# Window attention over 1024 tokens: the value product over two key tiles in every second step, the other products moved behind the transposes, their results read later

## The edit

The value product is made in steps 10, 12, 14, ..., over two key tiles each time, instead of one key tile in every step. The other products come behind the transposes of their step, not ahead of them, and most have moved to odd steps (TURN_STEPS); steps 2 and 26 hold one too. ScalarE reads the bank at the end of a step. VectorE reads it one step later, behind that step's copy. The order of `w`/`y`, `q`/`var` and `r`/`v` in the list has changed, and the second half of a window's result is stored behind the restacking of q.

```diff
-GRID_TURNS = [("var", 0, -1, 0), ("y", 0, -1, 0), ("w", 0, 1, 0), ("w", 1, 1, 0), ("k", 0, 1, 0),
+GRID_TURNS = [("var", 0, -1, 0), ("w", 0, 1, 0), ("y", 0, -1, 0), ("w", 1, 1, 0), ("k", 0, 1, 0),
               ("k", 1, 1, 0), ("r", 1, -1, 0), ("pj", 1, -1, 0), ("cz", 1, -1, 0), ("q", 0, 1, 0),
-              ("var", 1, -1, 0), ("y", 1, -1, 0), ("q", 1, 1, 0), ("v", 0, 1, 0), ("v", 1, 1, 0),
-              ("r", 0, 0, 0), ("pj", 0, 0, 0), ("cz", 0, 0, 0)]
-TURN_STEPS = [1, 2, 3, 4, 6, 9, 10, 12, 14, 17, 18, 19, 20, 21, 24, 26, 27, 31]
+              ("q", 1, 1, 0), ("var", 1, -1, 0), ("y", 1, -1, 0), ("v", 0, 1, 0), ("r", 0, 0, 0),
+              ("v", 1, 1, 0), ("pj", 0, 0, 0), ("cz", 0, 0, 0)]
+TURN_STEPS = [1, 2, 3, 5, 7, 9, 11, 13, 15, 17, 19, 21, 23, 25, 26, 27, 29, 31]
+KT_RUN = 2
...
@@ sync: body
-                if there(w - 1, NWIN):
-                    store(w - 1, 1)
                 if there(w + 1, NWIN):
                     sp.wait_ge(taken["q"], count(w + 1, 1))
                     restack(sp, qstack[1 - p], qh, ql, slice(0, GT), Q_COPIES, q_stacked)
+                if there(w - 1, NWIN):
+                    store(w - 1, 1)
...
@@ tensor: body
+                    if there(v, NWIN):
+                        turn_half(v, u, 0, b)
+                        turn_half(v, u, 1, b)
                     for n, kind, half, at in turns_at(w, s):
                         product(w, p, n, kind, half, at)
-                    if there(v, NWIN):
-                        turn_half(v, u, 0, b)
-                    if there(v, NWIN):
-                        turn_half(v, u, 1, b)
-                    step = value_step(w, s)
+                    step = value_step(w, s) if (s - LAG) % KT_RUN == 0 else None
                     if step:
-                        v, g, kt = step
+                        v, g, first = step
...
-                        for h in range(NH):
-                            mm = t.matmul(o_ps[HD * h:HD * (h + 1), col:col + QG * P],
-                                          vals[pv][:, kt, HD * h:HD * (h + 1)], probs_t[g % 2][:, h, kt, :],
-                                          start=(kt == 0), stop=(kt == QT - 1))
-                        if kt == QT - 1:
+                        for kt in range(first, first + KT_RUN):
+                            for h in range(NH):
+                                mm = t.matmul(o_ps[HD * h:HD * (h + 1), col:col + QG * P],
+                                              vals[pv][:, kt, HD * h:HD * (h + 1)], probs_t[g % 2][:, h, kt, :],
+                                              start=(kt == 0), stop=(kt == QT - 1))
+                        if first + KT_RUN == QT:
                             mm.then_inc(group_done, 1)
...
@@ scalar: body
-                    for _, kind, half, at in turns_at(w, s):
-                        read_bank(kind, half, at, p)
...
                         a.activation(probs[:, b, :], score[:, b, :], ACT.Exp, bias=row_min[:, b:b + 1], scale=-1.0,
                                      accum_out=row_sum[:, p, s:s + 1]).then_inc(exp_done, 1)
+                    for _, kind, half, at in turns_at(w, s):
+                        read_bank(kind, half, at, p)
...
@@ vector: body
-                    for _, kind, half, at in turns_at(w, s):
-                        read_bank(kind, half, at, p)
...
                         v_.tensor_copy(probs_t[g % 2][:, h, 4:8, qi * P:(qi + 1) * P],
                                        t_ps[:, 1, :].rearrange("p (k q) -> p k q", k=4)).then_inc(pt_copied[1], 1)
+                    for _, kind, half, at in turns_at(w, s - 1) if s else turns_at(w - 1, UNITS - 1):
+                        read_bank(kind, half, at, p)
```

More of the change, by code:

```diff
@@ L985, in body @@
                     v, u = (w, s - 2) if s >= 2 else (w - 1, s - 2 + UNITS)
+                    if there(v, NWIN):
+                        turn_half(v, u, 0, b)
+                        turn_half(v, u, 1, b)
                     for n, kind, half, at in turns_at(w, s):
                         product(w, p, n, kind, half, at)
-                    if there(v, NWIN):
-                        turn_half(v, u, 0, b)
-                    if there(v, NWIN):
-                        turn_half(v, u, 1, b)
-                    step = value_step(w, s)
+                    step = value_step(w, s) if (s - LAG) % KT_RUN == 0 else None
                     if step:
-                        v, g, kt = step
+                        v, g, first = step
                         pv = p if s >= LAG else 1 - p
                         col = (g % 2) * QG * P
-                        if kt == 0:
+                        if first == 0:
                             last = v * UNITS + (g + 1) * GROUP
```

## The computation

```python
def mha(x, qkv_w, proj_w, proj_b, rel_table, rel_idx):
    B, N, D = x.shape                      # second block: 49, 1024, 128
    qkv = (x @ qkv_w.T).reshape(B, N, 3, NUM_HEAD, hd).transpose(2, 0, 3, 1, 4)
    q, k, v = (qkv[0], qkv[1], qkv[2])
    attn = jnp.einsum('bhnd,bhmd->bhnm', q, k) * hd ** 0.5
    bias = rel_table[rel_idx.reshape(-1)].reshape(N, N, NUM_HEAD).transpose(2, 0, 1)
    attn = jax.nn.softmax(attn + bias[None], axis=-1)
    out = jnp.einsum('bhnm,bhmd->bhnd', attn, v).transpose(0, 2, 1, 3).reshape(B, N, D)
    return out @ proj_w.T + proj_b

def tblock(x, ...):
    net = mha(x, ...) + x
    net = layernorm(net, ln_g, ln_b)
    shortcut = net
    net = net @ fc1_w.T + fc1_b
    net = net @ fc2_w.T + fc2_b
    return net + shortcut
```

## Baseline

| what | value |
|---|---|
| median of three runs | 5491.66 us |
| span of the profiled execution | 5497.5 us |
| TensorE (PE) busy | 5032.1 us, 92% |
| VectorE (DVE) busy | 4340.5 us, 79% |
| ScalarE (ACT) busy | 4068.0 us, 74% |
| stretch 1200 to 5100 us: PE, DVE, ACT busy | 3785.85, 3216.53, 3148.09 us of 3900 |
| granted TensorE clock there | 0.99 |
| nine copies of the value product's result (two a window), first and last start | 2934.8 and 3252.0 us |

### Its profile

The page is one execution under the profiler, slowest core; times in us unless marked ns, Lnnn a source line. Parts: engine busy times, 40 slices in busy tenths (PEclk is TensorE's granted clock), DMA queues, the critical chain, the costliest instruction groups (busy, mean ns, idle before and its releaser), DMA issues. The chain is left out here.

```text
span 5497.5 us, 131212 instructions
## 1 busy us (share of the span) xinstructions
PE 5032.1 (92%) x46382; PEld 3088.9 (56%) x46382; DVE 4340.5 (79%) x6776; ACT 4068.0 (74%) x6972; POOL 817.3 (15%) x447
## 2 busy tenths in 40 slices
PE   3898888988899999999999999999999999999963
PEld 1555555555456555555555555556555555555642
DVE  5787878877688888888888888888888888888843
ACT  0566666665688888888888888888888888888864
POOL 1232332323011111111111111011111111111100
PEclk9999999999899999999999999999999999999986
DMA  6554455544111111111111111111111111111148
GB/s 218 124 131 125 125 130 129 133 124 104 50 44 45 37 40 46 40 42 40 46 40 41 40 46 34 43 43 47 34 41 45 43 39 40 46 41 41 36 204 363
DMA packets 213743, 423.40 MB, mean 77 GB/s; under 512 B 58800, under 2 KB 126896, under 8 KB 210352
## 3 DMA queue, kind: packets, MB, share of 16 engines
q1 hardware_dynamic: 195632, 359.84, 23.8%
q10 hardware_dynamic: 16400, 28.38, 1.4%
q0 software_dynamic: 1008, 25.69, 1.1%
HBM read 131.14 MB, written 77.07 MB: 38 GB/s over the span
## 5 line engine op out<-in xcount | busy, mean ns | idle before, releaser
L1132 DVE CUSTOM_DVE_ANT_0 g_score<-g_s_ps,gbias 128x1024 f32<-128x1024 f32 x1568 | 1920.5, 1225 | 510.4 <-PE g_s_ps L982 398.4
L1085 ACT ACTIVATE g_probs<-g_score,row_min 128x1024 f32<-128x1024 f32 x1568 | 1799.2, 1147 | 267.3 <-DVE row_min L1132 264.3
L966 PEld LDWEIGHTS g_t_ps<-ident,g_probs 128*128 128x128 f32 x12544 | 1456.4, 141 | 458.7 <-issue 317.3
L966 PE MATMUL g_t_ps<-ident,g_probs 128*128 128x128 f32 x12544 | 1632.9, 273 | 2.0 <-ACT g_probs_t L1076 1.3
L1144 DVE COPY g_probs_t<-g_t_ps 128x512 f32<-128x512 f32 x1568 | 1075.6, 686 | 111.7 <-PE g_t_ps L966 109.4
L1076 ACT ACTIVATE g_probs_t<-g_t_ps 128x512 f32<-128x512 f32 x1568 | 931.9, 594 | 258.4 <-PE g_t_ps L966 245.7
L982 PE MATMUL g_s_ps<-g_kstack,g_qstack 128*128 128x512 f16 x3136 | 954.1, 386 | 69.9 <-issue 59.5
L1007 PE MATMUL g_o_ps<-g_probs_t,g_vals 128*32 128x256 f32 x12544 | 1004.5, 392 | 4.9
L982 PEld LDWEIGHTS g_s_ps<-g_kstack,g_qstack 128*128 128x128 f16 x3136 | 178.9, 97 | 718.0 <-issue 601.0
L1169 POOL TENSOR_SCALAR inv_wide<-g_row_inv 128x512 f32<-128x512 f32 x98 | 146.5, 1495 | 1813.9 <-DVE g_row_inv L1154 1813.9
L1007 PEld LDWEIGHTS g_o_ps<-g_probs_t,g_vals 128*32 128x32 f32 x12544 | 249.3, 108 | 272.0 <-issue 270.0
(11 more groups left out here) (139 smaller groups left out, 5645.2 us busy)
## 6 DMA issues: line engine op xcount, KB each, us to landing
stack<-parts SPq DMA_DIRECT2D x1024, 98.0 KB
chunk<-in_x SPq DMA_DIRECT2D x49, 512.0 KB, 8.2
strip<-in_x SPq DMA_DIRECT2D x32, 784.0 KB, 4.2
net<-done_strip SPq DMA_DIRECT2D x32, 784.0 KB, 3.6
tokens<-net SPq DMA_DIRECT2D x49, 512.0 KB, 4.0
g_kstack<-g_kh SPq DMA_DIRECT2D x392, 64.0 KB, 2.0
g_kstack<-g_kl SPq DMA_DIRECT2D x392, 64.0 KB, 2.0
g_qstack<-g_qh SPq DMA_DIRECT2D x392, 64.0 KB, 2.0
```

The lines of the kernel that those rows point to most:

```text
L966: mm = t.transpose(t_ps[:, k, m * P:(m + 1) * P], probs[:, b, at:at + P], c["ident"][:, :])
L1085: a.activation(probs[:, b, :], score[:, b, :], ACT.Exp, bias=row_min[:, b:b + 1], scale=-1.0, accum_out=row_sum[:, p, s:s + 1]).then_inc(e ...
L1132: v_.tensor_tensor_reduce(score[:, b, :], s_ps[:, b, :], c["gbias"][:, h, at:at + GW, :].rearrange("p r c -> p (r c)"), 1.0, 3.0e38, ALU.a ...
```

## Measured

Change in run time: +1.6%.

The changed kernel takes 5583.35 us (median of four runs, 5576.94 to 5587.28), the kernel before in the same comparison 5490.26 us. The ratio is 1.016, with an interval of 1.0148 to 1.0173: slower, by 93 us.

A forecast was written before the change was run, and what follows sets the result against it. TensorE was taken to bound the grid stage; 3.7 us of added waits less 2.9 us saved made 0.8 us a window, about 38 us over 48 windows. Forecast 5525 us, 8 times in 10 within 5440 to 5595.

The forecast's parts named there:

- TensorE is the limit, and its slots add up: Grid stage: TensorE's starts follow with no gap, nearly all of a 79.3 us window is slots; ScalarE, VectorE have few us spare.
- The value product over two tiles saves 2.2 to 3.7 us a window: Sixteen slots fewer: 0.14 us lost at each value-product slot's entry and exit, up to 0.09 us more in transposes before it.
- v waits about 2.0 us for the read of r: Steps 26 and 27: v product waits for VectorE's 1.2 us reduction, 686 ns copy and 689 ns read of r.
- Waits at steps 1 to 3 of twice 0.6 us, and 0.5 us at steps 7 and 26: var, w, y wait behind ScalarE's reads, its 1.15 us exponential and a 1122 ns window read; smaller waits at 7 and 26.
- Sum of waits 3.7 us a window: TensorE's added waits for reads of the one product bank, at steps 1 to 3, 7, 26 and 27, total 3.7 us.
- The net of 0.8 us a window over 48 windows is the whole loss: 3.7 us of waits less 2.9 saved, about 38 us slower over 48 windows; other stages untouched.
- The rival, 5410 us: Full 0.23 us gained per step pair, only r-to-v wait exposed: window gains 3.7 less 2.0 us; faster by over 0.2%: 0.28.

## Looking back

### Why the prediction had the side right and the size wrong

The main cause of the measured 93 us is one wait: the product bank is held by r until VectorE reads it, behind the reduction and the copy of the following step, while the v product of that step already stands at the head of TensorE's queue. It costs 2.05 us in each of 48 windows, 98 us in all. With that one read moved into the step that makes r, and nothing else, the kernel took 5466.92 us, 116 us less than the changed kernel and 0.5% less than the kernel before; of the 116 us some 99 are in the windows, and nearly all the rest is at the loop's end, where the gaps shrank by 13 us and no long one was left. The loss itself falls into 59 us in the steady windows (78.71 us against 77.49) and about 34 us at the end of the loop body. The prediction had 38 us for the first and nothing for the second.

- **TensorE is the limit, and its slots add up.** Right. Before, a window within the loop takes 77.49 us, all but 0.3 us of it slots; the 79.3 us that was taken for a window holds half a gap of the loop's end besides. VectorE and ScalarE had more in hand than the few us named: they were busy for 82 and 81% of the stretch, which leaves some 14 us a window.
- **The value product over two tiles saves 2.2 to 3.7 us a window, taken as 2.9.** The direction was right, the term too small: the slots show 4.0 us with the new places of the products, above even the upper bound. The pair of tiles takes 1.00 us (0.14 saved), and the transposes that no value product follows take 0.87 instead of 0.97 us (0.10 saved), which the prediction held for possible but counted only in part.
- **v waits about 2.0 us for the read of r.** Right: 2.05 us, in the order of reduction, copy, read that was named, and gone with the one edit. The trace shows VectorE idle for 1.60 us just before, so it is the order of its instructions and no lack of time that made TensorE wait. The Trainium skill, "TensorE: Matmul & The Clock Gate", section "Architectural detail: the array is 16× 32×32, not 1× 128×128", says that the queues of ScalarE and VectorE are strictly first in, first out; by that rule, the trace agrees: the read came third though its data had been there since step 26.
- **Waits at steps 1 to 3 of twice 0.6 us, and 0.5 us at steps 7 and 26.** The first two were nearly right: 0.60 and 0.41 us. The other two came to 0.27 and 0.54 us, 0.8 in place of 0.5; at step 26 it was GpSimd's widening of the reciprocals that ended the wait, which the prediction did not name.
- **Sum of waits 3.7 us a window.** This is the step that failed first. It is 5.2 us. The largest missing piece, 0.91 us, is at step 10: the list of readers of the bank was gone through, but not ScalarE's copy of the finished value product, which now comes behind the exponential and the read of k of step 9. With that copy one step earlier step 10 went from 3.31 to 2.40 us. Another 0.46 us is at steps 6, 12 and 23, where transposes wait for the copies of the step before.
- **The net of 0.8 us a window over 48 windows is the whole loss.** This failed too, and by more. The steady windows lost 1.22 us each, 59 us. The other 34 us lie mostly at the end of the loop body, a term that the prediction put at nothing without a reason: the gaps there grew by 24 us, of which 6 are the longer product ahead of them and so no loss, and the steps right behind them, where the clock stood at its lower level for 39 us more in all, took 12 us more. That names 30 of the 34 us; the rest is not broken down. (The sum was also 5 us above the forecast: 5491.66 and 38 are 5530, not 5525.)
- **The rival, 5410 us, with only the r wait exposed and a full 0.23 us gained in each pair.** The gain was near what it says (4.0 against 3.7 us a window), but eight other steps waited too. It is by accident near the 5415.64 us of the kernel in which the waits of steps 10 and 27 were taken away.

The parts of the change do not add up to the whole. With the pairing alone (the value product over two tiles in the kernel before) the kernel took 5494.32 us against 5497.06 (ratio 0.9994, 0.9984 to 1.0003): slots got cheaper by 4.1 us a window, and waits took it all back. Half of these came where short steps of 1.32 us outran VectorE, which needs about 1.9 us for its reduction and copy, most of the rest where reads of the bank or of the value product's result came too late. With the changed order and places but a value product in every step it took 5766.85 us, in a single run. With products in nearly all odd steps the two kinds of steps are alike (2.40 and 2.18 us), and that, by the lengths of the steps, is what lets the pairing pay; a kernel with the pairing and the new places but all reads as before was not run. Nor was the moved store of the second half tried by itself; TensorE waited for no DMA between 1500 and 5200 us before or after.

Open is why the gap at the loop's end was longer in some crossings. The Trainium skill, "Runtime: NRT & Kernel Launch", section "Instruction fetch mechanics", says that a taken branch to code outside the fetched pages stops an engine until they have come. The trace agrees in that the gap, 1.8 to 3.1 us before and 2.5 to 4.4 us after, has no releaser and stands only at the loop's end. The longer kind was seen only in the two kernels in which v waits for r in step 27, and went away with that wait; how the one brings the other is not shown.

### What to carry to other kernels

Where several products share one bank, count for each turn the whole chain until its reader reaches it in program order, against the distance to the next turn; turns in neighbouring steps need their reads ahead of the other work of the step. Do the same for every buffer that the changed steps hand over, not only the one the change is about. Merging work to save changes between kinds of matmuls gained nothing here where a step was left at 1.32 us against 1.9 us of VectorE's work, and 81 us where nearly all steps stayed longer than that work. So keep a step longer than the slowest other engine's work in it.

### What the runs showed of the hardware

- Transposes of 128 x 128 in f32, eight of them, took 0.97 us from start to start ahead of a value product in four strips of 32 columns, but 0.87 us ahead of a full-width product or the scores. A 512-column product took 0.99 us ahead of a value product and 0.86 us otherwise. So the transposes and the product each take about 0.1 us more when the strips come next, and the first two tiles in a row took 1.00 us against twice 0.57.
- The granted clock fell to 0.50 at some of the gaps at the loop's end, at nine of 22 before and at 14 of 22 after, and nowhere else between the second window and the last. In the kernel after, behind a gap of 4.39 us, the first scores, the transposes and the value product took 0.83, 1.84 and 1.86 us from start to start, about twice their slots. Waits of 1.8 us inside a window were followed by no such fall.
